# Four zero products on TensorE between the variance and the first transposes of a transformer layer

### What does this kernel compute?

```python
x = x + 0.5 * ffn(layernorm(x), W1, b1, W2, b2)      # relu(x @ W1 + b1) @ W2 + b2, 128 -> 512 -> 128
x = x + attn(layernorm(x), Wq, bq, ..., rel_k, rel_v) # softmax((q k + q rpk) / sqrt(8)) (v + rpv) @ Wo + bo
x = x + 0.5 * ffn(layernorm(x), W1, b1, W2, b2)
```

### What was edited?

When `zeros` is set, TensorE now also waits for the variance of the first norm, and then issues four products of the zeroed tile (128 x 128 by 128 x 512, bf16) into the third bank of `ps_x`, ahead of the wait for the constants and of the transposes. No other engine's program changes.

```diff
-WARM_NORM, WARM_SPLIT, WARM_END = (7, 3), 8, 4
+WARM_UP, WARM_NORM, WARM_SPLIT, WARM_END = 4, (7, 3), 8, 4
...
             pe.wait_ge(zeros_set, 1)
-
+            pe.wait_ge(var_made, 1)
+            warm(WARM_UP, ps_x[:, 1024:1536])
 
             pe.wait_ge(cst_loaded, 16)
             for hf in range(2):
                 transpose_half(0, hf)
```

### What does the profiler show before the change?

How to read it: one execution, slowest core, us unless ns; L and a number is a source line. 1 busy time by engine, 2 the same in 40 slices (tenths; PEclk the granted TensorE clock), 3 DMA queues, 4 the chain that set the end, 5 groups by cost and what they waited for, 6 DMA issues and landing times.

```text
span 140.8 us, 6586 instructions; the slowest of 8 cores (136.8 to 140.8 us)
## 1 busy us (share of the span) xinstructions
PE 124.3 (88%) x3020; PEld 107.6 (76%) x3020; DVE 111.5 (79%) x163; ACT 91.6 (65%) x122; POOL 28.0 (20%) x47
## 2 busy tenths in 40 slices
PE   0079988889999999978999999999999999899773
PEld 0057955478999899867888998799889888787462
DVE  5387266965799999997969799999999999444822
ACT  3025916889869999897688569839957565911041
POOL 8439044203850000000000000260000016000220
DMA  4797952336993191370000000000000000000001
GB/s 106 130 268 139 313 159 60 88 88 129 219 247 84 45 172 18 84 140 9 5 5 5 5 0 5 5 5 0 5 5 23 7 5 5 5 19 5 0 0 37
DMA packets 20378, 9.31 MB, mean 66 GB/s; under 512 B 14208, under 2 KB 19840, under 8 KB 20224
## 3 DMA queue, kind: packets, MB, share of 16 engines
q1 hardware_dynamic: 20352, 8.91, 26.7%
HBM read 6.28 MB, written 2.62 MB: 63 GB/s over the span
## 4 chain that ended last, share of the span: by engine, by line
PE 78%; DVE 9%; ACT 5%; DMA 3%; issue 3%; POOL 1%; ACTq 0%; DVEq 0%; POOLq 0%
PE ps_s L437 14%; PE ps_s L430 11%; PE ps_x L479 7%; PE ps_x L501 6%; PE ps_x L451 5%; PE ps_x L459 5%; PE ps_s L566 4%; PE ps_s L442 4%; DMA weights<-x 3%; PE ps_s L479 3%; PE ps_x L575 3%; PE ps_x L553 2%; PE ps_x L528 2%; ACT weights L750 2%; PE ps_x L543 2%
## 5 line engine op out<-in xcount | busy, mean ns | idle before, releaser
L742 ACT COPY weights<-ps_s 128x1024 f32<-128x1024 f32 x32 | 31.8, 1020 | 10.3 <-PE ps_s L437 9.4
L1062 DVE TENSOR_TENSOR weights<-weights,mb 128x2048 f32<-128x2048 f32 (+1 forms) x17 | 36.8, 2174 | 0.0
L750 ACT ACTIVATE weights<-weights 128x2048 f32<-128x2048 f32 (+1 forms) x17 | 30.8, 1817 | 3.5 <-DVE weights L1062 3.5
L430 PE MATMUL ps_s<-qh,k 128*128 128x64 bf16 x512 | 25.6, 193 | 0.8 <-DVE k L315 0.5
L437 PE MATMUL ps_s<-qq,tr 128*128 128x32 bf16 x640 | 26.2, 194 | 0.0
L430 PEld LDWEIGHTS ps_s<-qh,k 128*128 128x128 bf16 x512 | 21.0, 98 | 3.7 <-issue 1.2
L437 PEld LDWEIGHTS ps_s<-qq,tr 128*128 128x128 bf16 x640 | 22.4, 100 | 0.0
L1038 DVE TENSOR_TENSOR mtmp<-weights 128x1024 f32<-128x1024 f32 x15 | 18.3, 1217 | 1.8 <-ACT weights L742 1.6
L1310 POOL TENSOR_TENSOR rstd<-var,minus_half 128x1 f32<-128x1 f32 x4 | 2.6, 654 | 82.1 <-DVE var L1086 82.1
L1053 DVE TENSOR_REDUCE top<-ps_x 128x4 f32<-128x512 f32 x16 | 10.9, 682 | 2.8 <-PE ps_x L451 2.8
L501 PE MATMUL ps_x<-weights,tv 128*32 128x64 f32 x640 | 12.0, 221 | 0.2 <-ACT weights L750 0.2
(11 more groups left out here) (145 smaller groups left out, 186.6 us busy)
## 6 DMA issues: line engine op xcount, KB each, us to landing
tv<-relv_ext SPq DMA_DIRECT2D x1, 1536.0 KB, 10.0
qq<-stack_q SPq DMA_DIRECT2D x6, 256.0 KB, 5.2
stack_q<-weights SPq DMA_DIRECT2D x6, 192.0 KB, 3.5
qh<-stack_q SPq DMA_DIRECT2D x6, 128.0 KB, 4.5
weights<-stk SPq DMA_DIRECT2D x1, 576.0 KB, 7.9
stack_q<-weights SPq DMA_DIRECT2D x6, 96.0 KB, 2.5
w_sb<-w SPq DMA_DIRECT2D x2, 256.0 KB, 4.5
stack_q<-weights SPq DMA_DIRECT2D x3, 128.0 KB, 2.7
```

What stands on the lines that cost most here:

```text
L430: pe.matmul(bank[:, 2 * UQ * a:2 * UQ * (a + 1)], k2[:, a, P * c:P * c + P], qh[:, g % 2, 2 * a:2 * a + 2, UQ * j:UQ * j + UQ], start=(a = ...
L742: act.copy(dst, src).then_inc(evacuated, 1)
L750: act.activation(v, v, ACT.Exp, scale=SCALE).then_inc(exped, 1)
L1062: dve.tensor_tensor(v, v, m, ALU.subtract).then_inc(shifted, 1)
```

### How fast was the old version?

| What | Before |
|---|---|
| median of 3 runs | 142.44 us (142.3 to 142.63) |
| time of the profiled execution | 142.77 us |
| span of its slowest core (core 1) | 140.8 us |
| spans of its eight cores | 136.8 to 140.8 us |
| TensorE busy | 124.3 us, 88% of the span |
| VectorE, ScalarE, GpSimd busy | 111.5, 91.6 and 28.0 us |
| chain that ended last, by engine | TensorE 78%, VectorE 9%, ScalarE 5%, DMA 3% |
| granted TensorE clock of each core | 0.999 to 1.000 |

### Faster or slower?

New time over old: 1.0816, so slower.

The changed kernel took 154.66 us (153.96 to 155.9, four executions) against 142.53 us before (142.3 to 143.15, four executions): a ratio of 1.0816, with a 95% interval of 1.0737 to 1.0894. It is slower by 12 us, where a gain of 0.8 us was forecast.

The account below looks back on a forecast made before the run. TensorE was taken as the bound, at half speed where the change acts. An earlier clock rise saves 0.8 us, less 0.15 us of delay, leaving 0.7 us: 141.6 us predicted, range 140.8 to 142.4 us.

Parts of the forecast that it names:

- push the first transpose back: Before TensorE's first transpose: four products from 6.03 us take about 1.8 us at half speed, delaying it 0.1 to 0.2 us.
- an earlier rise of the clock: First layer's up-projection: clock rises 1.7 us earlier on average over cores, each microsecond moved saving half, 0.8 us.
- Behind this stretch, TensorE remains the bound: Rest of the kernel after the first layer's up-projection: TensorE still sets the pace, so the 0.7 us gain reaches the end.
- The way to the other side: Start of the first layer: the clock's rise stays put on the slowest core, products only push back transposes; 142.6 us.

### Why was the prediction wrong?

The main cause of the outcome is the granted clock. With the four zero products in front of the transposes, the chip lowers one to four pairs of neighbouring cores from 1.00 to 0.81 of TensorE's clock: in 15 of 15 executions, against 4 of 35 of the kernel before. In the profiled executions the fall came at 13 to 14.5 us and lasted to the end. In the first of them the lowered cores took 149.6 to 151.4 us and the others 135.9 to 138.3 us. The time is that of the slowest core, so one lowered pair is enough.

Point by point:

- That the four zero products, started at the variance, would run on TensorE for about 1.8 us and push the first transpose back by 0.1 to 0.2 us: right. They started 0.15 us behind the end of the variance and took 1.87 us (plain proportion from seven such products in 1.67 us at full speed gives 1.9 us at half). The first transpose came 1.80 us behind the variance on every core, against 1.70 us before: a delay of 0.10 us.
- That an earlier rise of the clock saves 0.8 us in the up-projection: right in kind, somewhat small. The sixteen records of the up-projection took 4.42 us in the mean of the cores and 5.43 us before, 1.0 us less. Where the clock stayed up, a gain reached the end: over all executions with every core's clock on record, cores of pairs that were not lowered ended at 137.75 us in the median, 138.5 us before. With the block's products fed zeros the three executions without a lowered pair took 139.91 to 141.08 us.
- "Behind this stretch, TensorE remains the bound, so the gain should reach the end": this is the step that failed. It had no term for the granted clock behind the stretch, which was 1.00 throughout the profiled execution before. TensorE did remain the bound, its share of the last chain on core 1 grew from 78% to 90%, and for that very reason a clock of 0.81 cost the lowered cores 12.7 us against the others of the same execution.
- The way to the other side that was named, a clock that rises no earlier on the slowest core, at 142.6 us, did not happen: the slowest core's sixteen records took 4.12 us. The one that did was not among the cases.

What brings the lower grant was narrowed down, not settled. Shown by the runs: it is not the zero products as such, since the same four run at the start of the program, with idleness behind them, left the time without a lowered pair at 0.9975 of before and were lowered in 3 of 11 executions. Real data in the first block's products count: with both projections of the block fed zeros, one execution in four was lowered, against six of six of the changed kernel on the same chip. The down-projection's real data are not needed: with it alone fed zeros, five of six executions were lowered, on a chip where the kernel before was lowered in none of seven. It is not the length of the dense stretch alone: with the down-projection doubled in the kernel before, three of four executions had no lowered pair, the profiled one with 64 fp32 records in a row at full speed and a granted clock of 1.00, and with the up-projection doubled three of four had none.

Indicated, not shown: that the up-projection at full speed must fall on both cores of a pair while VectorE's and GpSimd's work and the loads run beside it. With that work held back until the up-projection was done, and with the whole start held behind loads, no pair was lowered in four executions each. Against it stands that the doubled up-projection ran at full speed beside busy VectorE and GpSimd from 12 to 14 us, and its clock stayed at 1.00. Both runs with held work were on a chip on which the changed kernel itself is not known to have run, so a difference between chips remains open; in each of its own three series of executions the changed kernel was lowered every time. If the chips differ, a plainer account is left: that real products at full speed on both cores of a pair early enough are all it takes.

### What carries over to other kernels?

In this kernel four products that brought TensorE to full speed earlier won 1.0 us in the products behind them, and the price was the granted clock of the whole rest. Read the granted clock by core and by stretch before a change is valued by local durations, and run it often enough to count how often a pair is lowered. A forecast for an all-core kernel that is bound by TensorE should have the clock's fall as a case with a price: here about 12 us.

### What did the hardware show that was not expected?

- The lower grant goes by pairs of neighbouring cores: 0 and 1, 2 and 3, 4 and 5, 6 and 7 were lowered together, with one to four pairs in an execution, while the next pair could run at 1.000. Of 54 lowered pairs one is an exception: with the up-projection doubled, core 2 shows 0.82 and core 3 shows 1.000, though their spans are alike (156.6 and 157.3 us).
- In the profiled executions a lowered core stays at 0.81 through more than 130 us, though the same work keeps 1.00 in the profiled execution of the kernel before. Weaker cases exist that were not profiled: in three executions of the kernel before, all on the chip of the two runs with held work, one or two pairs have a mean clock of 0.98 on both cores.
- It depends on values: with the first block's products on zeros the kernel took 140.72 us in the median, with one of four executions lowered; on real data it took about 154 us, with all lowered.
- A wait can cost clock as well: with VectorE's and GpSimd's work held until the up-projection was done, TensorE of one core waited idle for 4.42 us, its granted clock was 0.50 from 20 to 25 us, and the kernel took 147.22 us where 142 was expected.
